# Moving a small spread and four transposes one score further back in a graph attention layer

## The diff under test

In the loop over the eight tiles of the output attention, the second spread and the four transposes of hout are issued by TensorE behind score 2 instead of behind score 1. All else is as it was: the wait for om_ready stays behind score 2, and now stands directly behind the transposes.

```
                 score(HEADS, i, hd, (hout, hout))
-                if i == 1:
+                if i == 2:
                     spread_out(1)
                     for k in range(TPH):
                         last = nc.tensor.transpose(at.ps_turn[0][:, k * P:(k + 1) * P], hout[:, k * P:(k + 1) * P],
                                                    ident[:])
                     last.then_inc(om_turned, 1)
                 if i == 2:
                     pe.wait_ge(om_ready, 1)
                 if i >= 2:
                     at.pe_turn(pe, HEADS, i - 2, ident)
```

## The computation

```
def gat_layer(x, graph, W, b):
    h = x @ W
    s = jnp.einsum('bnd,bmd->bnm', h, h) * graph
    s = jnp.where(s == 0.0, NEG_INF, s)
    a = jax.nn.softmax(s, axis=2)
    return jnp.einsum('bnm,bmd->bnd', a, h) + b
heads = jax.vmap(lambda W, b: gat_layer(flow_x, graph, W, b))(Wh, bh)
...
x = jax.nn.leaky_relu(cat, negative_slope=0.01)
out = gat_layer(x, graph, W_out, b_out)
return jax.nn.leaky_relu(out, negative_slope=0.01)
```

## The kernel as it stood

| | before |
|---|---|
| median of 3 runs | 422.22 us (422.17 to 422.76) |
| profiled execution, its own time | 422.21 us |
| its span, first to last instruction, slowest core | 420.4 us |
| spans of the eight cores | 417.1 to 420.4 us |
| mean granted TensorE clock of the cores | 0.972 to 0.982 |
| busy share of the span: PE, DVE, ACT, POOL | 91%, 74%, 72%, 39% |
| chain that ended last: PE, DVE, ACT, issue | 48%, 12%, 6%, 3% |

### Its profile

How to read it: one execution, slowest core, us unless ns; L and a number is a source line. 1 busy time by engine, 2 the same in 40 slices (tenths; PEclk the granted TensorE clock), 3 DMA queues, 4 the chain that set the end, 5 groups by cost and what they waited for, 6 DMA issues and landing times.

```text
span 420.4 us, 7976 instructions; the slowest of 8 cores (417.1 to 420.4 us)
## 1 busy us (share of the span) xinstructions
PE 384.5 (91%) x3120; PEld 199.5 (47%) x3120; DVE 312.8 (74%) x572; ACT 303.9 (72%) x475; POOL 163.1 (39%) x140
## 2 busy tenths in 40 slices
PE   6877999999997889999999999999998999689684
PEld 5763334334344344545454445454433467466453
DVE  3689899999766896878777777777516774784783
ACT  4799799998834687777767676868546756965882
POOL 3205799999920554444434443535300010000003
PEclk9978999999999999999999999999999999699999
DMA  5790000000000000000000000000000000000001
GB/s 142 217 186 12 0 2 0 0 2 0 1 2 1 2 0 2 2 2 2 2 0 2 2 2 2 0 2 2 2 0 1 2 2 2 0 2 2 0 2 27
DMA packets 9333, 6.58 MB, mean 16 GB/s; under 512 B 7120, under 2 KB 8272, under 8 KB 9296
## 3 DMA queue, kind: packets, MB, share of 16 engines
q1 hardware_dynamic: 9296, 6.07, 5.9%
HBM read 5.81 MB, written 0.26 MB: 14 GB/s over the span
## 4 chain that ended last, share of the span: by engine, by line
PE 48%; DVE 12%; ACT 6%; issue 3%; DVEq 0%; POOL 0%; ACTq 0%
PE bank L717 12%; PE bank L875 11%; PE bank L690 7%; DVE l_prob L662 5%; PE bank L729 4%; PE bank L1561 3%; ACT l_prob L1722 2%; ACT l_prob L1728 2%; PE bank L1546 2%; PE bank L905 2%; DVE l_pt L709 2%; PE bank L1499 1%; ACT l_prob L669 1%; PE bank L892 1%; PE bank L866 1%
## 5 line engine op out<-in xcount | busy, mean ns | idle before, releaser
L680 POOL TENSOR_SCALAR l_prob<-l_prob,l_rowinv 128x1024 f32<-128x1024 f32 x64 | 71.6, 1119 | 90.0 <-DVE l_rowinv L676 88.2
L669 ACT ACTIVATE l_prob<-l_prob,l_negmax 128x1024 f32<-128x1024 f32 x72 | 82.5, 1146 | 32.0 <-DVE l_negmax L662 32.0
L662 DVE CUSTOM_DVE_ANT_0 l_prob<-bank,mask 128x1024 f32<-128x1024 f32 x72 | 87.5, 1217 | 12.9 <-PE bank L875 11.7
L163 POOL TENSOR_TENSOR l_r<-l_r,l_ex 128x1024 f32<-128x1024 f32 x32 | 75.7, 2390 | 25.7 <-ACT l_ex L542 25.6
L690 PEld LDWEIGHTS bank<-ident,l_prob 64*128 64x128 f32 x1152 | 44.5, 138 | 53.1 <-issue 35.1
L709 DVE COPY l_pt<-bank 128x512 f32<-128x512 f32 x72 | 49.5, 687 | 26.3 <-PE bank L690 26.3
L875 PE MATMUL bank<-y,xt 64*128 64x512 f32 x256 | 63.4, 606 | 0.9 <-DVE l_negmax L662 0.6
L702 ACT ACTIVATE l_pt<-bank 128x512 f32<-128x512 f32 x72 | 42.5, 590 | 18.2 <-PE bank L690 17.4
L690 PE MATMUL bank<-ident,l_prob 64*128 64x64 f32 x1152 | 49.8, 225 | 4.0 <-DVE l_pt L709 3.5
L717 PE MATMUL bank<-l_pt,twin 128*64 128x512 f32 x224 | 52.6, 600 | 0.0
L536 ACT ACTIVATE l_r<-l_zc,l_nagg 128x1024 f32<-128x1024 f32 x32 | 36.6, 1145 | 7.4 <-DVE l_zc L378 7.2
(11 more groups left out here) (298 smaller groups left out, 567.3 us busy)
## 6 DMA issues: line engine op xcount, KB each, us to landing
pairs<-in_adj_dram SPq DMA_DIRECT2D x4, 1024.0 KB, 11.8
l_ww<-in_L_gnn_Wh_dram SPq DMA_DIRECT2D x2, 256.0 KB, 17.5
x<-in_x_dram SPq DMA_DIRECT2D x1, 256.0 KB, 3.1
l_r<-in_L_gnn_H_dram SPq DMA_DIRECT2D x1, 256.0 KB, 4.4
l_wo<-in_L_gnn_W_out_dram SPq DMA_DIRECT2D x1, 256.0 KB, 16.0
out_dram<-x SPq DMA_DIRECT2D x1, 192.0 KB, 2.4
l_w_in<-in_L_gnn_W_dram SPq DMA_DIRECT2D x2, 32.0 KB, 2.6
l_fcw<-in_L_gnn_fcW_dram SPq DMA_DIRECT2D x2, 32.0 KB, 5.3
```

Source lines behind the costliest of these rows:

```text
L163: nc.gpsimd.tensor_tensor(r[s % 4][:], r[s % 4][:], ex[s % 2][:], ALU.add).then_inc(S["t_done"], 1)
L662: self.nc.vector.tensor_tensor_reduce(out=self.prob[i % 4][:], in0=score, in1=mask, scale=-1.0, scalar=3.0e38, op0=ALU.add, op1=ALU.min, a ...
L669: self.nc.scalar.activation(self.prob[i % 4][:], self.prob[i % 4][:], ACT.Exp, bias=self.negmax[:, c], scale=-1.0, accum_out=self.rowsum[: ...
L680: self.nc.gpsimd.tensor_scalar(self.prob[i % 4][:], self.prob[i % 4][:], self.rowinv[:, i % 4:i % 4 + 1], 1.0, ALU.mult, ALU.mult).then_in ...
```

## Timing with the edit

Change in run time: +0.49%.

With the spread and the four transposes behind score 2 the kernel takes 424.62 us (median of 7 runs, 423.62 to 426.13), against 422.43 us before in the same comparison (7 runs, 421.66 to 423.68). The ratio is 1.0049 with a 95% interval of 1.0031 to 1.0067: slower, by 1.3 to 2.8 us.

A forecast was written before the change was run, and what follows sets the result against it. Bound by a ring of short steps on several engines, its chain of waits naming VectorE and ScalarE, not TensorE. 0 removed, 1.8 us added: 422.2 + 1.8 = 424.0 us, range 423.1 to 424.7.

The forecast's parts named there:

- Score 2 starts earlier: TensorE, once mask 0 gives up its bank: score 2 at about 319.55 us instead of 320.29, 0.74 us earlier.
- The gain in mask 2 leads nowhere: VectorE: mask 2 starts earlier by score 2's gain, but VectorE then waits longer for exponential 1.
- The forecast's rival: Score 2's 0.74 us carries along, the late exponential is made good in later tiles: 421.5 us; chances faster 0.04, same 0.05.
- the ring of score and mask: Repeating score and mask steps of the tiles, along which the rival had score 2's 0.74 us earlier start carry.
- The transposes end late and ScalarE takes om behind them: Transposes end at about 322.2 us instead of 320.36; om starts 0.25 us behind, at 322.45; exponential 1 is 1.8 us later.
- TensorE's own wait for om ends earlier than the exponential and costs nothing: TensorE waits for om before turning tile 0 and making score 3, but exponential 1 ends later still; no size added.
- All behind shifts by the same amount: VectorE's reciprocal 1, copy 0, mask 3 and all behind them shift by exponential 1's 1.8 us.
- the clock of the layers behind: Granted clock in later layers, whose phase shifts, named as something that could blur the size; no size of its own.

## Looking back

### Why the prediction was right on the direction and the cause, and a little off on the size

**The main cause.** The change makes the kernel slower since ScalarE, which works in order, has its copies out of PSUM to om (the transposed features) and hd (the spread ones) ahead of exponential 1, and the transposes that om needs end late. (Mask, exponential and turn 0, 1, ... are VectorE's, ScalarE's and TensorE's work on that tile; the stage is what lies between the start of mask 0 and the first matmul of the next layer's block, L1499.) Counted from the start of mask 0, the transposes end at 3.87 us instead of 2.13, the copy to om starts at 3.90 instead of 2.42, exponential 1 starts at 4.87 us instead of 3.37, and the next layer's first matmul comes 1.50 us later on every core. Two runs show it outright. With three more copies on ScalarE ahead of exponential 1 and TensorE's order as before, exponential 1 was 1.43 us late, mask 3 was 1.47 us late, and on the cores whose TensorE clock stayed full the stage ended 1.48 us late. With the change in place but TensorE freed of its wait for om, TensorE turned tile 0 0.76 us earlier and nothing was won: 26.58 us to the end of the stage in both. The Trainium skill says in "TensorE: Matmul & The Clock Gate", section "Architectural detail: the array is 16× 32×32, not 1× 128×128", that ScalarE and VectorE take their queues strictly first in, first out; the trace agrees, with ScalarE idle for 1.39 us ahead of om, although by the timeline the row maximum that exponential 1 needs had been read by 318.72 us, 1.5 us before om began at 320.25.

**Step by step.**

- *Score 2 starts earlier.* The prediction had it 1.32 us behind mask 0; it starts at 1.29 instead of 2.06. Right. It takes 0.97 us until the spread, against 1.05 forecast; in the kernel before it was 0.98 us from score 2 to TensorE's next work (320.29 to 321.27).
- *The gain in mask 2 leads nowhere.* Right: mask 2 starts at 2.69 instead of 3.38 us, and VectorE then stands idle for 2.22 us until exponential 1 ends. The forecast's rival, by which score 2's 0.74 us earlier start carries along the ring of score and mask and the kernel ends not slower, did not come about: none of it reached mask 3.
- *The transposes end late and ScalarE takes om behind them.* Right, but this is the term that was mis-sized. The prediction put 0.25 us between the end of the transposes and om, a figure with no row behind it; the row of the kernel after shows 0.03 us (319.56 + 0.66 = 320.22, om at 320.25). With the 0.08 us of score 2 this makes the forecast 1.8 us where the stage shows 1.50.
- *TensorE's own wait for om ends earlier than the exponential and costs nothing.* Right as the kernel stands, shown by the run that took it away. But it is a second limit just below: with exponential 1 moved ahead of om, 2.45 us earlier, only 0.45 of the 1.50 us came back, since turn 0 then waited for om. With both waits gone (the transposes into another PSUM half, so that TensorE doesn't wait, and exponential 1 ahead of the copies) the stage took 0.30 us more than in the kernel before.
- *All behind shifts by the same amount.* Right inside the stage, to 0.02 us, but not shown for the total. The total rose by 2.2 us (1.3 to 2.8 by the interval), not by 1.50. The mean of all cores' spans rose by 1.8 us, and by 1.4 us in the kernel whose TensorE doesn't wait for om and whose stage is equally long: about 1.6 us together, which the stage explains. What is left shows in the slowest core alone, and the interval of the total holds 1.50.

So the total of 424.62 us, 0.6 us above the forecast of 424.0 and just under the upper end of its range (424.7), owes something to luck. The stage was forecast 0.3 us too long; the total rose by some 0.7 us more than the stage, where the forecast named the clock of the layers behind but gave it no size; and the kernel before took 0.2 us more in this comparison than the 422.2 that the sum started from. The first two partly cancel.

**What stays open.** In the layer that follows, from its first L1499 to that of the layer after, the cores took 36.2 to 37.2 us in the profiled execution before and 36.3 to 38.0 us after, four of them 38.0, at a lower granted clock. Windows of the slowest core, before and then after:

```profile
345.00:365.00 20.00, 16.67 (x127) 11.26 (x127) 12.48 (x26) 14.76 (x25) 2.22 (x6) 0.89 0.00 1
365.00:385.00 20.00, 17.84 (x189) 12.32 (x185) 14.95 (x39) 14.14 (x25) 0.57 (x3) 0.94 0.01 2
```

```profile
345.00:365.00 20.00, 16.17 (x136) 11.05 (x135) 12.05 (x25) 15.38 (x26) 2.22 (x6) 0.93 0.00 1
365.00:385.00 20.00, 19.14 (x173) 12.93 (x172) 14.59 (x38) 12.98 (x24) 0.57 (x3) 0.81 0.01 2
```

The granted clock of 0.81 in place of 0.94 from 365 to 385 us is on that core alone in this profile. The parts of the two slowest cores' spans, before and after, are 318.2 and 316.4 us ahead of mask 0, 25.1 and 26.6 in the stage, 37.1 and 38.0 in the next layer, and 40.0 and 41.9 behind it; over the eight cores the last part took 40.0 to 41.1 us before and 40.0 to 41.9 us after. So the slowest core's rise is made up of parts that vary from core to core as much as the change costs. Over all the kernels tried, 38.0 us came up on 16 of 56 cores, and on none of 8 before; one profile of the kernel before is too little to say whether a later stage brings it on or chance does. The runs' own spans leave it as open: averaged over the runs, the slowest core stood 1.7 us above the mean of the eight in the kernel before, and 2.0 to 2.3 us above it in the changed kernel and in the four others that were run more than once, also in the one whose stage was only 0.30 us longer.

### What to carry to other kernels

A piece of work put into the idle time of one engine is not free if another engine has its product ahead of something on the critical chain: find, on each engine that consumes it, what stands behind it in order, and price that. When two waits hang on the same product, taking away one shows only the difference to the other; here taking away TensorE's wait for om won nothing, taking om out of the way of exponential 1 won 0.45 us, and both together won 1.2 us of the stage. To measure half a per cent that lies in one stage, count from a mark at its start to one at its end on every core: that held to 0.02 us, where the totals of one kernel spread over 2 to 3 us.

### What the runs showed of the hardware

The handover from TensorE's last transpose to a waiting copy on ScalarE took 0.03 to 0.04 us by the rows, in the kernel after and in that with the transposes alone moved; the ends of TensorE's work are modelled in the profile. I had allowed 0.25 us.

TensorE's clock can fall inside a stage of small waits. With three more copies on ScalarE ahead of exponential 1 and nothing else changed, TensorE stood idle for about 2.35 us ahead of the turn of tile 1, and on four of eight cores the granted clock of the 14 us around it was 0.88, between the two levels of 1.2 and 2.4 GHz, as it fell for a part of them (0.50 from 324 to 326 us on one such core): a score took 2.08 us instead of 1.11, and the stage 1.2 to 1.3 us more. With the change, which starts exponential 1 equally late but splits TensorE's idle time into pieces of 0.61, 0.69 and 0.88 us, no core lost clock in the stage. The Trainium skill's page "TensorE: Matmul & The Clock Gate", section "What's actually happening", has the engine throttled by default and activity releasing it; these four cores agree, and the other four show that the same idle time need not bring the fall.
